# The lower parts of a layer's weights, made by GpSimd between the attention's keys instead of by VectorE

## What was changed

VectorE's two subtractions of 128 x 1152 go. GpSimd makes them in four pieces, of 640, 512, 640 and 512 columns, one behind the keys of each of the blocks 3, 4, 5 and 6. Each waits for ScalarE's upper part of its weight. TensorE waits for the four pieces on a semaphore of their own, once, before the first use of the weights; the other waits on `ff_lo` are renumbered.

```diff
+        w1_lo = sem("w1_lo")
...
-            attention_keys(1)
+            for t in range(2, T):
+                keys(1, t)
+                if t in (3, 4, 5, 6):
+                    m, c = (t - 3) // 2, ((slice(0, 5), slice(5, 9))[(t - 3) % 2])
+                    pool.wait_ge(ff_hi, FF_PARTS["w1"] + m + 1)
+                    pool.tensor_tensor(w_l1_lo[:, m, c, :], w_l1[:, m, c, :], w_l1_hi[m][:, c, :].bitcast(F32),
+                                       ALU.subtract).then_inc(w1_lo, 1)
...
-            attention_and_norm(1, 1, 4, [(w_l1_lo[:, m], w_l1[:, m], w_l1_hi[m], FF_PARTS["w1"] + m + 1)
-                                         for m in range(2)], lambda p: lower_x("x1", X_lo, XT[1], X_hi, p),
+            attention_and_norm(1, 1, 4, (), lambda p: lower_x("x1", X_lo, XT[1], X_hi, p),
...
-                pe.wait_ge(ff_lo, FF_PARTS["x1"] + 1 + p)
+                if p == 0:
+                    pe.wait_ge(w1_lo, 4)
+                pe.wait_ge(ff_lo, 1 + p)
```

More of the change, by code:

```diff
@@ L1968, in project_out @@
                            hp == 0 and e == 0, hp == HP - 1 and e == E0 - 1)
-            pe.wait_ge(ff_lo, FF_PARTS["w3"])
+            pe.wait_ge(ff_lo, 4)
             rope2_job(0, 0)
@@ L2054, in _ @@
                     ins.then_inc(logits_full, 1)
-                pe.wait_ge(ff_lo, FF_PARTS["w3"] + 1 + p)
+                pe.wait_ge(ff_lo, 5 + p)
                 if p == 0:
```

## The program it belongs to

```python
def _swiglu(x, w1, w3, w2):
    return jax.nn.silu(x @ w1.T) * (x @ w3.T) @ w2.T
...
scores = jax.nn.sigmoid(x @ w_gate.T)
```

## Baseline

| what | value |
|---|---|
| time, median of 3 runs | 685.27 us (684.52 to 685.34) |
| profiled execution, its own time | 679.6 us |
| span of that execution | 677.7 us |
| TensorE busy | 573.1 us, 85% |
| VectorE busy | 485.7 us, 72% |
| GpSimd busy | 318.5 us, 47% |
| ScalarE busy | 234.3 us, 35% |
| 104 to 124 us of the span: VectorE busy | 18.8 of 20 us |
| the same 20 us: GpSimd busy | 8.8 of 20 us |

### Its profile

The page is one execution under the profiler, slowest core; times in us unless marked ns, Lnnn a source line. Parts: engine busy times, 40 slices in busy tenths (PEclk is TensorE's granted clock), DMA queues, the critical chain, the costliest instruction groups (busy, mean ns, idle before and its releaser), DMA issues. The chain is left out here.

```text
span 677.7 us, 13338 instructions
## 1 busy us (share of the span) xinstructions
PE 573.1 (85%) x5481; PEld 453.7 (67%) x5481; DVE 485.7 (72%) x820; ACT 234.3 (35%) x425; POOL 318.5 (47%) x286
## 2 busy tenths in 40 slices
PE   3586969679965888899999999999997688779996
PEld 1244834457854466788888888888884524557886
DVE  2997288767466659879797888888664667576764
ACT  0264526633513334022130404040303139375540
POOL 5522244010022258979797979797806258100000
PEclk9887998969985899999999999999998979899999
DMA  9910060000000015989594959586804000008311
GB/s 276 323 23 1 1 245 1 3 0 1 1 0 1 15 17 163 230 176 253 118 261 108 270 114 248 133 219 152 211 13 187 0 1 2 2 3 310 126 63 31
DMA packets 25995, 72.92 MB, mean 108 GB/s; under 512 B 5632, under 2 KB 11504, under 8 KB 25328
## 3 DMA queue, kind: packets, MB, share of 16 engines
q1 hardware_dynamic: 23248, 65.24, 36.2%
q10 hardware_dynamic: 2688, 6.84, 3.3%
HBM read 66.76 MB, written 1.11 MB: 100 GB/s over the span
## 5 line engine op out<-in xcount | busy, mean ns | idle before, releaser
L1744 PEld LDWEIGHTS psum<-stage,big 128*128 128x128 f32 x1280 | 151.7, 192 | 6.8 <-issue 1.6
L1744 PE MATMUL psum<-stage,big 128*128 128x128 f32 x1280 | 154.9, 276 | 1.5 <-DVE big L1411 1.5
L629 POOL TENSOR_TENSOR rstd<-vareps,minus_half 128x4 f32<-128x4 f32 x22 | 23.2, 1054 | 174.8 <-DVE vareps L1027 174.8
L702 POOL TENSOR_TENSOR big<-big 128x512 f32<-128x512 f32 x43 | 55.2, 1283 | 6.5 <-DVE big L1398 6.4
L1398 DVE TENSOR_TENSOR big<-psum,big 128x1024 f32<-128x1024 f32 x43 | 52.4, 1220 | 6.0 <-PE psum L1603 5.4
L1601 PE MATMUL psum<-KX_r,ctxR_sb_r 128*128 128x512 f32 x128 | 54.4, 425 | 0.0
L1603 PE MATMUL psum<-KX_r,PT_r 128*128 128x512 f32 x128 | 50.5, 395 | 0.0
L1602 PE MATMUL psum<-stage_r,PT_r 128*128 128x512 f32 x128 | 50.1, 391 | 0.0
L881 ACT ACTIVATE KX_r<-stage 128x1280 fp32r<-128x1280 f32 x8 | 10.2, 1273 | 100.3 <-DMA stage<-in_w_l 100.3
L1601 PE MATMUL psum<-PT_r,stage_r 128*128 128x512 f32 x100 | 44.0, 440 | 1.0 <-DVE KX L1275 0.5
L933 ACT ACTIVATE PB<-PB,rsum 128x64 f32<-128x64 f32 x128 | 31.5, 335 | 37.4 <-DVE rsum L1390 37.4
(11 more groups left out here) (279 smaller groups left out, 1344.6 us busy)
## 6 DMA issues: line engine op xcount, KB each, us to landing
stage<-in_w_l SPq DMA_DIRECT2D x16, 512.0 KB, 6.2
gate_ring<-kept_outputs SPq DMA_DIRECT2D x32, 256.0 KB, 8.1
VX<-kept_outputs SPq DMA_DIRECT2D x32, 256.0 KB, 4.5
stage<-in_w_l ACTq DMA_DIRECT2D x1, 4224.0 KB, 31.7
OC<-kept_outputs SPq DMA_DIRECT2D x16, 256.0 KB, 9.5
XT<-kept_outputs SPq DMA_DIRECT2D x16, 256.0 KB, 8.6
small<-kept_outputs SPq DMA_DIRECT2D x16, 256.0 KB, 7.9
PB<-kept_outputs SPq DMA_DIRECT2D x16, 256.0 KB, 6.3
```

The costliest lines, as they stand in the source:

```text
L702: settle(pool.tensor_tensor(yb[:, :, 0:4, :], yb[:, :, 0:4, :], yb[:, :, 4:8, :], ALU.add))
L1744: ins = pe.matmul(ACC[:, 128 * t:128 * t + 128], x[:, 128 * t:128 * t + 128], w, start=first and t % 4 == 0, stop=True, skip_group_check=True)
```

## Measured

The kernel now needs 0.55% more time.

| | kernel before | with the change |
|---|---|---|
| median | 682.63 us (22 runs, 678.43 to 687.35) | 686.06 us (22 runs, 682.25 to 692.07) |
| ratio to before | | 1.0055, 95% interval [1.0028, 1.0082] |
| span of the profiled execution | 677.7 us | 683.7 us |
| VectorE busy | 485.7 us | 483.1 us |
| GpSimd busy | 318.5 us | 322.2 us |

The change makes the kernel slower by 0.55%, which is 3.8 us at a time of 682.6 us, with an interval of 1.9 to 5.6 us. VectorE lost two instructions of 1.35 us, GpSimd got four of together 5.7 us.

What follows compares the result with a forecast made beforehand. GpSimd's in-order pieces and keys were taken to delay VectorE's last block, on which the rest hangs, from 124.11 to 126.3 us; the 2.2 us loss arrives whole: 685.27 + 2.2 = 687.5 us, between 686.1 and 689.0 us.

Steps and rivals of the forecast that it cites:

- the 2.7 us taken from VectorE: Second attention, VectorE: two subtractions of 1.35 us go; they lie on the path, so VectorE alone would be done earlier.
- The case in which the keys are not held up: Keys of block 4: upper part earlier or pieces fit GpSimd's gaps; about 683.2 us; faster by over 0.2% had chance 0.07.
- The hold-up of the keys: GpSimd, block 4: first piece waits for ScalarE until 111.76 us; keys begin at 113.3 us, scores come 3.5 us late.
- The pace behind it: GpSimd from 111.76 us: four pieces and four keys, 13.3 us; last keys ready at 125.1 us, VectorE's last maximum at 126.3.
- The lower clock: TensorE after its new wait: a lower clock may add a few tenths of a us.

## Review

### Why the prediction was right

**The outcome and its main cause.** The change was forecast to cost 2.2 us (0.33%), and the measured cost is 0.55% (0.28% to 0.82%). In the traces the second attention, from ScalarE's first upper part to the first reciprocal root behind it, grew from 25.28 to 27.44 us, by 2.16 us. The main cause is the wait of GpSimd for ScalarE's upper part, put ahead of the keys of block 4 in an engine that works in order. The same amount of work in the same places without this wait left the stretch at 22.74 us; with each piece one block later, and so the wait behind the keys of block 4, it was 24.16 us (ratio of times 0.9956, 0.9922 to 0.9991).

**How far the number agrees.** The forecast of 687.5 us, between 686.1 and 689.0 us, was counted from a time before of 685.27 us, the median of three executions; over 22 executions the kernel before took 682.63 us. As a growth it was 2.2 us, between 0.8 and 3.7 us. The ratio stands for 3.8 us, at the upper end of that, and its interval, 1.9 to 5.6 us, holds the forecast. The stretch agrees to less than 0.1 us, and in part by luck, as told below.

**The gain was real.** The prediction said that the 2.7 us taken from VectorE lie on the path. With GpSimd's pieces put behind all keys the stretch was 22.52 us, 2.76 us less than before the change, and the kernel faster, 0.9939 (0.9904 to 0.9975). Counted from VectorE's maximum of block 3, the last before the change acts, it is 2.55 us less. The change loses this gain and 2.16 us besides, 4.7 to 4.9 us in all. The case in which the keys are not held up was put at 683.2 us; the sum behind it, 685.27 - 2.7, gives 682.6 us.

**The hold-up of the keys was sized right.** The prediction took the end of the upper part plus one piece of 1.56 us, and had the keys of block 4 start 2.7 us behind the start of the upper part and the scores 3.5 us late. The keys started 2.74 us behind it, the first two pieces took 1.54 and 1.28 us, and the scores started 4.74 us behind it where they had started 1.16 us behind it: 3.58 us late.

**The pace behind it was right in its number, and in part by luck.** The prediction let GpSimd's four pieces and four keys set the pace up to the last block. It put the end of the last keys 14.5 us behind the start of the upper part, and the last maximum 2.2 us late. The keys ended 14.19 us behind it (126.35 - 112.16), and the maximum was 2.17 us late. But in the changed kernel VectorE did not wait for the last two blocks: their maximums follow at its own pace of 2.9 us a block. What it waited for last was block 5, and there TensorE was late: the keys were ready at 119.89 us, and TensorE, at 1.2 GHz since 118 us, was busy with block 4 until it began these scores at 120.65 us. With the same change and TensorE's clock held up by 15 idle matmuls, put ahead of its wait for the keys of block 4, the maximum of block 5 came 9.07 us behind the upper part instead of 9.92 us, TensorE then waited for the keys of block 6 (0.70 us), and the last maximum stood 15.54 us behind the upper part instead of 15.69 us. That is the predicted pace. The fallen clock led to nearly the same place, and that it did is luck.

**What wait and work each cost.** Kernels with the wait put ahead of the keys of block 4, but all pieces behind the keys, show what the wait costs alone. With the clock held up by idle matmuls, whose results are overwritten, such a kernel had a stretch of 24.79 us, 2.1 to 2.3 us over that of the pieces behind all keys; wait and pieces together 27.30 us, 4.6 to 4.8 us over it; the pieces without the wait cost nothing that can be told (22.92 against 22.91 us, counted from VectorE's maximum of block 3). The wait uses up the idle time into which the pieces would have fitted, and from then on each of them delays the keys. Without the idle matmuls the wait alone already gave 27.21 us, 1.93 us over the kernel before, with no piece between the keys.

**The lower clock was named, and its size depends on what else is late.** The prediction gave it a few tenths. TensorE's granted clock did fall behind its 3.53 us without work: it was 0.50 from 118 to 120 us. In the changed kernel it costs 0.14 us at most (27.44 against 27.30 us with TensorE kept at work), too little to be told from nothing, since GpSimd's list is as late as TensorE. With the wait alone, where GpSimd is not the limit behind it, the same effect cost 2.42 us (27.21 against 24.79 us), and the expectation of 25.0 us for that kernel missed because it left the clock out.

**What stays open.** The stretch explains 2.16 us. The ratio stands for 3.8 us, with an interval that begins at 1.9 us, so whether there is more than the stretch shows was not settled. The parts of the profiled executions outside the stretch vary by more than this. The kernel with the change and TensorE kept at work was slower still, 1.0111 (1.0052 to 1.0169), at a stretch of 27.30 us, and nothing in the stretch shows why. For the kernels that gained, the ratios stand for more than their stretches too (4.2 us against 2.8 us with the pieces behind all keys, 3.0 us against 1.1 us with each piece one block later), though there the intervals hold the smaller numbers.

### What to carry to other kernels

Work moved to a half-idle engine was free here only where it did not bring a wait into that engine's list ahead of something that others need. Look up when its operand is ready, and put the work behind the last instruction that is due before that time: here the same four subtractions cost 2.16 us of the stretch behind the keys of blocks 3 to 6, and gave 2.76 us behind all the keys. And measure a small change over the stretch between two events around it, since single whole times that vary by over 1% cannot tell 2 us; take the first event on the engine that paces the stretch, since one on another engine moved by 0.2 us here.

### What the runs showed of the hardware that was not expected

**The clock of TensorE falls in or behind a short rest here.** One kernel had GpSimd's wait ahead of the keys of block 4, but all four pieces behind the keys (the wait alone). There TensorE had no work for 2.13 us, behind 4 us in which it had been busy for 2.55 us. The granted clock fell from 1.00 to 0.50 (1.2 GHz) within this rest, and the next scores took 1.98 us. In the kernel with the change the rest was longer, 3.53 us, but the clock stayed at 1.00 through it and fell only after TensorE had worked again for some 0.9 us, so that the scores took 1.17 us. With nine idle matmuls of 512 bf16 columns, 2.12 us, in the rest of the kernel with the wait alone, the clock stayed at 1.00, the scores took 1.09 us, and its stretch was 2.42 us shorter. The Trainium skill, TensorE: Matmul & The Clock Gate, section HAM oscillation, tells of TensorE throttled during a wait for a DMA, so that the next work starts at the lower clock. The kernel with the wait alone agrees, with a wait for another engine in place of a DMA; in the kernel with the change the next work started at the full clock and the fall came later.

**VectorE and GpSimd get in each other's way in the memory.** Before the change the keys of block 7 took GpSimd 3.08 us instead of 1.90 us. They started at 115.85 us, and VectorE's subtraction from two operands in SBUF had started at 115.82 us and took 1.35 us. In the timeline of the kernel before:

```profile
115.85 3.08 POOL L643 TENSOR_TENSOR KX<-KT,headcol 128x1024 f32<-128x1024 f32 x1 [0.97 <-PE psum L1650]
```

The excess is 1.18 us. With VectorE's subtractions gone all keys of blocks 4 to 7 took 1.90 or 1.91 us, and so did those of block 7 with the pieces behind all keys. It was on no path: TensorE wanted these keys only at 121.29 us. By the Trainium skill, SBUF — State Buffer, section Who interferes with whom, a VectorE instruction with two SBUF inputs contends with a GpSimd instruction that reads SBUF, and the later one is blocked until the first ends. This row agrees, with GpSimd 0.03 us the later and 1.18 us longer; it is one pair of instructions, and the order was not turned round to test it.
